# Node term of a window graph as float32 products on 32x64 tiles, with a narrower projection and pairwise maxima

### What does this kernel compute?

```python
y = affine(conv1x1(x, fc1_w, fc1_b), fc1_s, fc1_t)     # 24 channels
nodes = windows of 8x8                                  # (Bw, 64, 24)
idx = knn_idx(nodes, 9)
feat = concat([x_i, x_j - x_i])                         # 48
h = einsum('bnkc,oc->bnko', feat, ew) + eb              # 48 outputs
h = gelu(h * es + et, approximate=False)
h = max(h, over the 9 neighbours)
y = affine(conv1x1(h, fc2_w, fc2_b), fc2_s, fc2_t) + x
```

### Which lines change?

The node term leaves the projection, which keeps 192 columns (neighbour terms only), and so do the three splits and two subtractions. Instead, `node_term` multiplies the nodes (25 rows: 24 channels and the ones) by the node weights in float32, each product on 32 rows by 64 columns, with the nodes repeated for eight neighbours by a broadcast; four such products open the two banks of one half, and the three one-hot products of `gather` are added to them. The term for banks 0 and 1 of the next slot stands after `ranks`, ahead of the wait for the third split; that for banks 2 and 3 between the two halves of the gather. Groups are swapped between the halves (`h ^ u`), in the loads, the stores and the self weights too, so that four products have four different tiles. The reduce over eight neighbours becomes three pairwise maxima in place, and the maximum with the node itself one instruction on a layout that keeps windows together.

```diff
-        wp = sb("wp", [128, G * 2 * O])
-        ws = sb("ws", [128, 2, 128])
+        wp = sb("wp", [128, G * O])
+        wn = sb("wn", [128, O])
+        ws = sb("ws", [128, G, 128])
...
-        pb = sb("pb", [128, 2, 3, G, 2 * O], BF)
+        pb = sb("pb", [128, 2, 3, G, O], BF)
...
-                nc.scalar.copy(pb[:, k, part, :, :].rearrange("p g o -> p (g o)"), bank[:, 3, 0:2 * G * O]
+                nc.scalar.copy(pb[:, k, part, :, :].rearrange("p g o -> p (g o)"), bank[:, 3, 0:G * O]
...
-                nc.vector.tensor_reduce(top[:, k, :, :], gel[:, k, :, :, :].rearrange("p x k i -> p x i k"),
-                                        axis=mybir.AxisListType.X, op=ALU.max).then_inc(s["tree_done"], 1)
...
+                nc.vector.tensor_tensor(gel[:, k, :, 0:m, :], gel[:, k, :, 0:m, :], gel[:, k, :, m:2 * m, :], ALU.max
+                                        ).then_inc(s["tree_done"], 1)
...
-                mm(bank[:, 3, 0:2 * G * O], both, wp[:, :], start=True, stop=False, skip_group_check=True
+                mm(bank[:, 3, 0:G * O], both, wp[:, :], start=True, stop=False, skip_group_check=True
...
+            def node_term(n, b, wx, a):
+
+                at_least(pe, s["gel_done"], G * (n - 1) + 2 * (a + 1))
+                for u in range(2):
+                    for h in range(2):
+                        g = 32 * (2 * a + (h ^ u))
+                        mm(bank[64 * h:64 * h + O, QB[2 * a + u], :].rearrange("p (k i) -> p k i", k=NB),
+                           wn[g:g + C + 1, :],
+                           yb[g:g + C + 1, b, wx, u, :].unsqueeze(1).broadcast_to([C + 1, NB, NN]),
+                           start=True, stop=False)
+
             def gather(n, k, a):
 
                 for part in range(3):
                     for u in range(2):
                         for h in range(2):
-                            mm(bank[64 * h:64 * h + O, QB[2 * a + u], :], pb[64 * u:64 * u + 64, k, part, 2 * a + h, O:2 * O],
-                               i2b[64 * u:64 * u + 64, :].unsqueeze(1).broadcast_to([NN, NB, NN]),
-                               start=part == 0, stop=False)
...
                     gather(n, k, 0)
+                    node_term(n, b, wx, 1)
                     gather(n, k, 1)
...
                 if ahead1:
+                    node_term(n + 1, r1 // WX, r1 % WX, 0)
                     pe.wait_ge(s["lo_done"], n + 2)
                     pe.wait_ge(s["onehot_done"], n + 2)
-                    at_least(pe, s["gel_done"], G * (n + 1))
```

More of the change, by code:

```diff
@@ L43 @@
 for _name, _n in (("center", 128), ("mean4", G), ("norm4", G), ("ident", 128), ("prefix", 128),
-                  ("negi", NN), ("i2", NN),
+                  ("negi", NN),
                   ("w1", F), ("w2", 32), ("ls_row", 32), ("ln_g", 1), ("ln_b", 1), ("b1", 1), ("b2", 1), ("ls", 1),
@@ L47 @@
                   ("fc1", 128), ("s1", 1), ("b1f", 1), ("t1", 1),
-                  ("edge_a", G * 2 * O), ("edge_b", G * 2 * O), ("edge_t", G * 2 * O), ("es_row", O),
-                  ("self_a", 256), ("self_t", 256), ("es_self", 256),
+                  ("edge", G * O), ("node_a", O), ("node_b", O), ("node_t", O), ("es_row", O),
+                  ("self_a", 512), ("self_t", 512), ("es_self", 512),
                   ("fc2", 64), ("s2_row", 64), ("s2", 1), ("b2f", 1), ("t2", 1)):
@@ L120, in build @@
         negb = sb("negb", [128, G, NN], BF)
-        i2b = sb("i2b", [128, NN], BF)
         x1t = ht[:, :, :].rearrange("p (b u) l -> p b u l", b=2)
@@ L140, in build @@
         onehot = sb("onehot", [128, 2, G, NB, NN], BF)
-        pb = sb("pb", [128, 2, 3, G, 2 * O], BF)
+        pb = sb("pb", [128, 2, 3, G, O], BF)
         gel = sb("gel", [GR, 2, G, NB, NN])
-        top = sb("top", [GR, 2, G, NN])
-        og = sb("og", [GR, 2, G, SR, WX, WS])
+        og = sb("og", [GR, 2, G, WX, NN])
         bank = ctx.enter_context(nc.psum_tensor("bank", [128, 8, 512], F32))
@@ L274, in load_res @@
                         sp.dma_start(x1r[64 * u + C * h:64 * u + C * h + C, b, :, :],
-                                     x1_d[i, h:G:2, C * u:C * u + C, :].rearrange("a c l -> c a l")).then_inc(x1r_in[b], 16)
+                                     x1_d[i, (h ^ u):G:2, C * u:C * u + C, :].rearrange("a c l -> c a l")).then_inc(x1r_in[b], 16)
             def store_iter(i, b):
@@ L281, in store_iter @@
                     for h in range(2):
-                        dst = out[bass.ds(8 * q + (2 * h + u), 2, 4), :, bass.ts(st, SR), :]
+                        dst = out[bass.ds(8 * q + (2 * (h ^ u) + u), 2, 4), :, bass.ts(st, SR), :]
                         sp.dma_start(dst.rearrange("a c h w -> c a (h w)"), outs[64 * u + C * h:64 * u + C * h + C, b, :, :]
@@ L453, in self_gelu @@
                 act.wait_ge(s["self_mm"], G * i + (x + 1))
-                nc.scalar.activation(og[:, b, x, :, :, :].rearrange("p r w c -> p w r c"),
-                                     bank[0:GR, 7, 0:L].rearrange("p (w r c) -> p w r c", w=WX, c=WS), ACT.Gelu
+                nc.scalar.activation(og[:, b, x, :, :].rearrange("p w i -> p (w i)"), bank[0:GR, 7, 0:L], ACT.Gelu
                                      ).then_inc(s["selfg_done"], 1)
@@ L605, in _ @@
             nc.vector.scalar_tensor_tensor(c1[:, :], P("b1f"), P("s1"), P("t1"), ALU.mult, ALU.add)
-            nc.vector.tensor_tensor(wp[:, :], P("edge_a"), P("edge_b"), ALU.subtract)
+            nc.vector.tensor_tensor(wn[:, :], P("node_a"), P("node_b"), ALU.subtract)
+            nc.vector.tensor_tensor(wp[:, :].rearrange("p (g o) -> p g o", o=O),
+                                    P("edge").rearrange("p (g o) -> p g o", o=O),
+                                    P("es_row").unsqueeze(1).broadcast_to([128, G, O]), ALU.mult)
             nc.vector.tensor_tensor(ws[:, :, :].rearrange("p a m -> p (a m)"), P("self_a"), P("es_self"), ALU.mult
@@ L610, in _ @@
             dve.wait_ge(edge_set, 1)
-            wpv = wp[:, :].rearrange("p (g o) -> p g o", o=O)
-            nc.vector.tensor_tensor(wpv, wpv, P("es_row").unsqueeze(1).broadcast_to([128, 2 * G, O]), ALU.mult)
+            nc.vector.tensor_tensor(wn[:, :], wn[:, :], P("es_row"), ALU.mult)
             nc.vector.tensor_tensor(ws[:, :, :].rearrange("p a m -> p (a m)"), ws[:, :, :].rearrange("p a m -> p (a m)"),
@@ L615, in _ @@
             dve.wait_ge(edge_set, 2)
-            nc.vector.tensor_tensor(wp[:, :], wp[:, :], P("edge_t"), ALU.add)
+            nc.vector.tensor_tensor(wn[:, :], wn[:, :], P("node_t"), ALU.add)
             nc.vector.tensor_tensor(f2[:, :], P("fc2"), P("s2_row"), ALU.mult)
@@ L622, in _ @@
             nc.vector.tensor_copy(prefb[:, :], P("prefix"))
-            nc.vector.tensor_copy(negb[:, :, :], P("negi").unsqueeze(1).broadcast_to([128, G, NN]))
-            nc.vector.tensor_copy(i2b[:, :], P("i2")).then_inc(ready, 1)
+            nc.vector.tensor_copy(negb[:, :, :], P("negi").unsqueeze(1).broadcast_to([128, G, NN])).then_inc(ready, 1)
             dve.wait_ge(ready, 1)
@@ L722, in make_onehot, with pairs, with_self @@
                 last.then_inc(s["onehot_done"], 1)
-            def reduce(n, k):
-                dve.wait_ge(s["gel_done"], G * (n + 1))
-                nc.vector.tensor_reduce(top[:, k, :, :], gel[:, k, :, :, :].rearrange("p x k i -> p x i k"),
-                                        axis=mybir.AxisListType.X, op=ALU.max).then_inc(s["tree_done"], 1)
[L730 to L734, removed]
-                    dve.wait_ge(s["selfg_done"], G * (i + 1))
[L736 to L740, removed]
+            def pairs(n, k, m):
+                if m == G:
+                    dve.wait_ge(s["gel_done"], G * (n + 1))
+                else:
+                    dve.wait_ge(s["tree_done"], 3 * n + (2 if m == 1 else 1))
+                nc.vector.tensor_tensor(gel[:, k, :, 0:m, :], gel[:, k, :, 0:m, :], gel[:, k, :, m:2 * m, :], ALU.max
+                                        ).then_inc(s["tree_done"], 1)
+            def with_self(n, k, i, wx, b):
+                dve.wait_ge(s["tree_done"], 3 * (n + 1))
+                if wx == 0:
+                    dve.wait_ge(s["selfg_done"], G * (i + 1))
+                here = og[:, b, :, wx, :]
+                nc.vector.tensor_tensor(here, here, gel[:, k, :, 0, :], ALU.max).then_inc(s["og_done"], 1)
             def final(i, b, old, a):
@@ L761, in dve_slot @@
                 if tree:
-                    reduce(n - 1, 1 - k)
+                    pairs(n - 1, 1 - k, 4)
                 if ahead1:
@@ L769, in dve_slot @@
                 if tree:
-                    with_self(n - 1, 1 - k, it, wt, bt, 0)
+                    pairs(n - 1, 1 - k, 2)
                 if ahead3:
@@ L774, in dve_slot @@
                 if tree:
-                    with_self(n - 1, 1 - k, it, wt, bt, 1)
+                    pairs(n - 1, 1 - k, 1)
                 if ahead3:
                     mark8(n + 3, 1 - k)
+                if tree:
+                    with_self(n - 1, 1 - k, it, wt, bt)
```

(40 more changed lines are left out.)

### Where does the old version spend its time?

How to read it: one execution, slowest core, us unless ns; L and a number is a source line. 1 busy time by engine, 2 the same in 40 slices (tenths; PEclk the granted TensorE clock), 3 DMA queues, 4 the chain that set the end, 5 groups by cost and what they waited for, 6 DMA issues and landing times.

```text
span 2034.3 us, 47799 instructions
## 1 busy us (share of the span) xinstructions
PE 1790.6 (88%) x16178; PEld 952.7 (47%) x16178; DVE 1537.0 (76%) x4999; ACT 1258.5 (62%) x2602; POOL 504.8 (25%) x158
## 2 busy tenths in 40 slices
PE   6997999998899989898989899898989898888996
PEld 2443555554445544444444455454545454444552
DVE  5222233332799989898989989898989898989998
ACT  0001566664677767676767677676767676767774
POOL 5001465653122222121211222222212122212220
PEclk9998799997999999999999999999999999999998
DMA  7884244442000000000000000000000000000000
GB/s 138 149 145 101 57 108 106 109 109 76 8 22 22 22 23 22 23 19 5 22 22 22 23 22 22 23 22 23 22 23 22 13 20 14 22 23 22 15 15 15
DMA packets 145177, 85.77 MB, mean 42 GB/s; under 512 B 115264, under 2 KB 142144, under 8 KB 144832
## 3 DMA queue, kind: packets, MB, share of 16 engines
q1 hardware_dynamic: 144960, 82.83, 17.9%
HBM read 53.89 MB, written 28.90 MB: 41 GB/s over the span
## 4 chain that ended last, share of the span: by engine, by line
PE 84%; ACT 7%; issue 5%; DVE 3%; DMA 1%; SPq 0%; POOL 0%; ACTq 0%; DVEq 0%; POOLq 0%
PE bank L998 13%; PE bank L1004 12%; PE bank L818 8%; PE bank L961 8%; PE bank L970 7%; PE bank L933 5%; PE bank L975 4%; PE bank L858 3%; PE bank L841 3%; ACT pb L461 3%; PE bank L866 3%; PE bank L850 3%; PE bank L907 3%; PE bank L925 3%; PE bank L945 2%
## 5 line engine op out<-in xcount | busy, mean ns | idle before, releaser
L727 DVE TENSOR_REDUCE top<-gel 112x256 f32<-112x2048 f32 x196 | 728.3, 3716 | 22.7 <-issue 21.1
L469 ACT ACTIVATE gel<-bank 112x512 f32<-112x512 f32 x784 | 446.3, 601 | 152.0 <-PE bank L1004 147.9
L998 PE MATMUL bank<-i2b,pb 64*48 64x512 bf16 x4704 | 335.9, 390 | 26.0 <-issue 25.4
L1004 PE MATMUL bank<-onehot,pb 64*48 64x512 bf16 x4704 | 335.1, 388 | 23.4 <-issue 23.4
L346 POOL TENSOR_TENSOR rn<-nv,mhalf 128x28 f32<-128x28 f32 x28 | 134.3, 4796 | 885.4 <-DVE hsq L688 885.4
L461 ACT CAST pb<-bank 128x384 bf16<-128x384 f32 x588 | 282.0, 480 | 41.7 <-PE bank L970 40.3
L352 POOL TENSOR_TENSOR xa<-rnt,yb 128x512 f32<-128x512 f32 (+1 forms) x56 | 180.1, 3218 | 282.0 <-ACT rnt L434 282.0
L335 POOL TENSOR_TENSOR rs<-ve,mhalf 112x16 f32<-112x16 f32 x56 | 162.5, 2901 | 284.0 <-DVE ve L634 284.0
L720 DVE TENSOR_SCALAR onehot<-slot 128x256 bf16<-128x256 bf16 x1568 | 228.8, 223 | 2.1 <-ACT slot L518 2.1
L737 DVE TENSOR_TENSOR og<-og,top 112x128 f32<-112x128 f32 x392 | 141.6, 362 | 105.9 <-PE bank L961 96.6
L998 PEld LDWEIGHTS bank<-i2b,pb 64*48 64x48 bf16 x4704 | 114.9, 101 | 225.8 <-issue 146.5
(11 more groups left out here) (88 smaller groups left out, 2186.7 us busy)
## 6 DMA issues: line engine op xcount, KB each, us to landing
xrows<-in_x SPq DMA_DIRECT2D x24, 392.0 KB
xrows<-conv_d SPq DMA_DIRECT2D x112, 84.0 KB
xt<-in_x SPq DMA_DIRECT2D x112, 84.0 KB
x_d<-x1o SPq DMA_DIRECT2D x112, 84.0 KB
ht<-x_d SPq DMA_DIRECT2D x112, 84.0 KB
xt<-x_d SPq DMA_DIRECT2D x112, 84.0 KB
out<-x1o SPq DMA_DIRECT2D x112, 84.0 KB
conv_d<-x1o SPq DMA_DIRECT2D x24, 196.0 KB
```

The lines of the kernel that those rows point to most:

```text
L469: nc.scalar.activation(gel[:, k, x, :, :].rearrange("p k i -> p (k i)"), bank[0:GR, QB[x], :], ACT.Gelu).then_inc(s["gel_done"], 1)
L727: nc.vector.tensor_reduce(top[:, k, :, :], gel[:, k, :, :, :].rearrange("p x k i -> p x i k"), axis=mybir.AxisListType.X, op=ALU.max).then ...
L998: mm(bank[64 * h:64 * h + O, QB[2 * a + u], :], pb[64 * u:64 * u + 64, k, part, 2 * a + h, O:2 * O], i2b[64 * u:64 * u + 64, :].unsqueeze( ...
L1004: last = mm(bank[64 * h:64 * h + O, QB[2 * a + u], :], pb[64 * u:64 * u + 64, k, part, 2 * a + h, 0:O], onehot[64 * u:64 * u + 64, k, 2 * ...
```

### How long did it take before?

| | before |
|---|---|
| time, median of 3 | 2039.79 us |
| profiled execution, span | 2034.3 us |
| graph stage | from about 527 us to the end, 196 slots |
| busy in 1000 to 1100 us: TensorE / VectorE / ScalarE / GpSimd | 88.0 / 89.7 / 69.2 / 22.9 us |
| granted TensorE clock in that stretch | 0.97 |
| chain that ended last: TensorE / ScalarE / issue / VectorE | 84 / 7 / 5 / 3% |
| on that chain, identity products (L998) / one-hot products (L1004) | 13 / 12% |

### What was expected?

The prediction took TensorE to lead the graph stage's chain of waits, busy 88 of 100 us. Products balancing, nearly all its idle 0.92 us a slot goes: 0.95 x 196, about 185 us, so 1,855 us, range 1,790 to 1,930.

### Did it help?

The kernel now needs 11.1% more time.

The changed kernel took 2280.37 us (median of 4 runs, 2249.89 to 2334.05), the kernel before in the same comparison 2033.63 us: ratio 1.111, 95% interval 1.098 to 1.124. The ratio leaves out the two longest runs of the changed kernel, which lie over 1.5% above its fastest, so it is smaller than that of the two medians. The profiled execution took 2276.94 us with a span of 2275.1 us. The mean granted TensorE clock over the span was 0.862.

What follows compares the result with a forecast made beforehand.

Steps and rivals of the forecast that it cites:

- the products balance: TensorE, graph stage: 1.42 + 0.49 us a slot of removed work against 1.90 us for two added node terms.
- nearly all of TensorE's idle 0.92 us a slot would go: Graph stage: a node term fills TensorE's gap before the third split, and shorter splits shrink it; 0.95 x 196, about 185 us.
- the sum: Graph stage total: nearly all of TensorE's idle 0.92 us a slot goes, little else moves; about 185 us, giving 1,855 us.
- the four products run side by side: Node term on TensorE: four float32 products of 512 columns on four tiles take 0.95 us together, 1.90 a slot.
- the rival with pairs and 1.8 us a group: Node term: four 32x64 tiles run in pairs, 1.7 us more a slot, less 0.9 hidden; about 2,190 us; slower 0.07.
- VectorE and ScalarE get lighter: Graph stage: VectorE's 3.71 us reduce becomes maxima of 3.2 or rather 2 us; each ScalarE split loses about 0.16 us.

### Why was the prediction wrong?

The main cause: the node term as float32 products, four at a time, makes TensorE's work longer and leaves its stream with long stretches at half the clock (579 us in all, 92 before). Of the 249 us that the graph stage grew (1493.8 to 1742.4 us), 71 are work at the full clock (an iteration of seven slots takes 53.7 us instead of 51.2, 27.86 iterations), and 178 stand over that, as the mean clock in the stage falls from 0.97 to 0.84. The predicted time was 1,855 us.

- **That the products balance (1.42 + 0.49 us gone, 1.90 added) was wrong by half a microsecond a slot.** At the full clock the two node terms take 2.00 us a slot, where the identity products took 1.42. Between them each half of the one-hot products takes 0.77 us instead of 0.65, as it now follows a switch from other tiles and another type. The projection fell on the chain only from 0.72 to 0.52 us, not by 0.33, and the two subtractions from 0.42 to 0.30, not by 0.16. Together +0.58 + 0.23 - 0.20 - 0.12 = +0.49 us a slot, 3.4 us an iteration, about 96 us in all.
- **That nearly all of TensorE's idle 0.92 us a slot would go was the step with the larger error in the sum.** The iteration grew by 2.5 us where the products added 3.4, so only about 0.9 us an iteration, 0.13 a slot, came back (the shortest iterations compared). With the turns of the iterations and the half-clock stretches in it, TensorE's idle time from 550 to 1900 us went from 174 to 101 us, and not to nearly nothing. The step took the 0.83 us between the transposes (L983) and the projection (L970) of one slot for a wait for the third split. TensorE's own timeline of that slot in the kernel before shows something else:

```profile
1212.14 0.28 PE L991 MATMUL bank<-mts,prefb 128*128 128x256 bf16 x1 [0.46 <-ACT mts L502]
1212.52 0.91 PE L970 MATMUL bank<-wp,yb 128*128 128x384 f32 x2
```

TensorE stood 0.46 us for ScalarE's copy `mts`, ran the ranks for 0.28 us, and stood about 0.1 us for the split. The ranks stand ahead of the node term, so their wait stayed (0.47 us in the changed kernel). The same holds for the stage before, 550 to 1900 us, where the last column is TensorE's idle time just before the group of products:

```profile
L970 PE MATMUL bank<-wp,yb 128*128 128x384 f32 x348 | 149.6, 512 | 7.6 <-issue 5.1
...
L933 PE MATMUL bank<-yb,ws 128*112 128x448 f32 x198 | 94.3, 558 | 32.2 <-ACT og L454 32.2
L925 PE MATMUL bank<-par,rne 128*128 128x128 f32 x350 | 49.7, 282 | 33.3 <-ACT rnt L434 33.3
L907 PE MATMUL bank<-ht,par 128*128 128x448 f32 x100 | 49.1, 573 | 39.8 <-ACT yb L422 39.8
```

Of 174 us of idle time, only 7.6 stand before the projection, the place that the node term fills. Another 105 are waits for ScalarE ahead of second halves of the self term, the normalisation and fc1, and 12 the wait of the ranks. All of these stand ahead of the node term in TensorE's order, so it can't fill them; that some got shorter (at fc1 1.43 us instead of 1.59 an iteration) goes with the shorter splits. The remaining 49 us stand within the gather at turns of an iteration; there the changed kernel has 10.

- **The clock wasn't in the sum: it was put at nothing, and was the largest part of the miss, 178 us by the split above.** The kernel before fell to half at most turns of an iteration, after waits of 1.6 us and more, and was back within 7 us. The changed kernel fell after much the same wait, 1.4 us in the turn that was read, but stayed at half for up to 38 us, with TensorE busy nearly all the time. With every one-hot product of the changed kernel issued twice beside the same float32 products, the mean clock was 0.96 and the time over the shortest iterations 65 us instead of 245; with the eight float32 products of a slot in one group it was 0.95 and 57 us. So neither float32 as such nor the new order holds the clock down; which products fill the time does, as far as these runs go, and which property of them counts stays open.
- **That the four products run side by side was right** (1.00 us for four, 0.95 forecast); the rival with pairs and 1.8 us a group didn't happen at the full clock. That rival's 2,190 us came nearer to the measured time, but by a cause that wasn't there.
- **That VectorE and ScalarE get lighter was right and worth little.** The maxima took 2.5 us a slot instead of 3.7, but put alone into the kernel before they changed nothing (ratio 0.996, 0.990 to 1.002): VectorE, though 90% busy, wasn't what TensorE waited for. The shorter splits took about half a microsecond an iteration off TensorE's waits for ScalarE (4.7 to 4.2 us in a full-clock iteration).
- **The idea itself could pay.** With the node term's eight products in one group, ahead of both halves, the kernel took 1951.36 us, 4.9% less than before; eight took 1.03 us where four took 1.00. Both parts of the loss shrank with the second group gone: the shortest iteration from 53.7 to 48.3 us, the time over it from 245 to 57 us.

### What carries over to other kernels?

Here products on half of the row groups took the same time as products on all of them (1.00 and 1.03 us): put those that can share the array in one group, and count groups and switches, not products. An idle share averaged over slots doesn't lie in the one wait that was looked at. Where the chain passes through another engine, it hides what the first one did meanwhile, so read that engine's own timeline too; list the waits of a whole iteration, and see which stand behind the new work in the engine's order. A change in TensorE's mix can cost its clock: compare the time of one and the same product between stretches, and split the loss into full-clock iterations and the rest.

### What did the runs show of the hardware that wasn't expected?

TensorE stayed at a granted clock of 0.50 while busy 25.00 of 25.00 us, and 24 added bf16 products a slot raised the mean clock from 0.84 to 0.96, so that 247 us of added full-clock work cost 60.

GpSimd's times moved with what VectorE ran, on the same instructions. With the maxima alone in the kernel before, the 128x384 half of its product `xa` went from 5,378 to 2,115 ns on average. Before, 3.24 us of VectorE's reduce ran during each such product; with the pairwise maxima there was no reduce, and the product was 3.26 us shorter. The 128x512 half, during which no reduce ran, stayed about as it was (1,268 and 1,396 ns). The power `rn` (128x28) went the other way, from 4,796 to 6,750 ns. GpSimd has no share in the chain that sets the end in either kernel.
